# Loading own tiles and the pieces of x and u over two DMA queues instead of one, in a two-layer graph kernel

**Profiler page.** One profiled execution on the slowest core, in us unless ns is written; L12 is line 12 of the kernel. 1 busy time (PEld: TensorE's weight loads), 2 busy tenths in 40 slices (PEclk: granted clock), 3 DMA queues, 4 the chain that ended last, 5 costly groups with the idle time before them and its releaser, 6 DMA issues.

```text
span 415.0 us, 3779 instructions; the slowest of 8 cores (402.5 to 415.0 us)
## 1 busy us (share of the span) xinstructions
PE 240.2 (58%) x1304; PEld 115.0 (28%) x1304; DVE 184.9 (45%) x383; ACT 78.1 (19%) x138; POOL 131.0 (32%) x156
## 2 busy tenths in 40 slices
PE   0071286326926665953955292795965966757951
PEld 0020031003403211511521150352433533524520
DVE  0220621363331473346054336569577293349124
ACT  3042243223220632230153322030000000000000
POOL 4000046150251146222025422117537067342001
PEclk9998558665965958785796596595695989575955
DMA  8999999999999999999999999999999559965000
GB/s 179 213 219 214 222 220 257 267 266 258 263 265 253 263 265 265 265 269 264 267 264 265 271 261 278 336 354 317 336 337 268 219 145 292 336 206 156 0 0 25
DMA packets 29738, 99.81 MB, mean 241 GB/s; under 512 B 4562, under 2 KB 4818, under 8 KB 29202
## 3 DMA queue, kind: packets, MB, share of 16 engines
q0 software_dynamic: 15936, 57.02, 47.5%
q1 hardware_dynamic: 13778, 42.49, 41.9%
HBM read 99.24 MB, written 0.26 MB: 240 GB/s over the span
## 4 chain that ended last, share of the span: by engine, by line
DMA 51%; PE 13%; DVE 10%; issue 8%; another core or an unknown queue 8%; SPq 6%; POOL 2%; POOLq 0%; ACT 0%; DVEq 0%
DMA gathered_rows<-adj_part,list_of_quarters 47%; PE acc_groups L392 11%; DVE turned_rows L587 5%; DMA own_chunks<-adj_own 5%; SPq L328 4%; SPq L341 2%; PE acc_own L379 1%; POOL powered L916 1%; POOL gathered_rows L882 1%; PE end_z L423 0%; DVE in_tile L645 0%; DVE squares_and_eps L725 0%; POOLq L163 0%; DVE rsum L717 0%
## 5 line engine op out<-in xcount | busy, mean ns | idle before, releaser
L587 DVE STREAM_TRANSPOSE turned_rows<-gathered_rows 128x1024 f32<-128x1024 f32 x96 | 115.5, 1229 | 130.3 <-DMA gathered_rows<-adj_part,list_of_quarters 114.6
L882 POOL DMA_INDIRECT gathered_rows<-adj_part,list_of_quarters x96 | 91.8, 956 | 226.6 <-DVE turned_rows L587 129.8
L392 PE MATMUL acc_groups<-turned_rows,rhs_layer 128*64 128x256 f32 x768 | 114.4, 463 | 47.8 <-DVE turned_rows L587 42.3
L379 PE MATMUL acc_own<-own_chunks,rhs_layer 128*64 128x512 f32 x256 | 77.9, 736 | 46.1 <-DVE rhs_layer L576 23.5
L392 PEld LDWEIGHTS acc_groups<-turned_rows,rhs_layer 128*64 128x64 f32 x768 | 67.7, 169 | 99.0 <-DVE turned_rows L587 51.9
L528 ACT ACTIVATE x_own<-own_chunks 128x1024 bf16<-128x1024 f32 x64 | 67.6, 1056 | 145.2 <-DMA own_chunks<-adj_own 142.0
L379 PEld LDWEIGHTS acc_own<-own_chunks,rhs_layer 128*64 128x64 f32 x256 | 19.0, 161 | 77.5 <-issue 49.6
L535 ACT ACTIVATE acc_sb<-acc_groups 128x256 f32<-128x256 f32 x6 | 2.3, 383 | 169.3 <-PE acc_groups L392 130.8
L410 PE MATMUL small<-in_list,in_tile 128*128 128x112 bf16 (+4 forms) x64 | 6.2, 230 | 43.1 <-DVE in_list L650 43.1
L449 PE MATMUL acc_layer<-adj_late,hd_listed 128*64 128x512 f32 x48 | 19.6, 938 | 16.6 <-DVE hd_listed L752 16.6
L916 POOL TENSOR_TENSOR powered<-to_power,minus_half 128x4 f32<-128x4 f32 (+1 forms) x8 | 10.0, 1248 | 33.2 <-DVE to_power L727 33.1
(11 more groups left out here) (100 smaller groups left out, 105.5 us busy)
## 6 DMA issues: line engine op xcount, KB each, us to landing
own_chunks<-adj_own SPq DMA_DIRECT2D x128, 256.0 KB
own_chunks<-adj_own_own SPq DMA_DIRECT2D x4, 1024.0 KB
turned_rows<-u_tiles SPq DMA_DIRECT2D x8, 256.0 KB, 15.9
turned_rows<-x_tiles SPq DMA_DIRECT2D x8, 256.0 KB, 15.8
gathered_rows<-adj_part,list_of_quarters POOLq DMA_INDIRECT x96
x_own<-x_own SPq DMA_DIRECT2D x1, 256.0 KB, 7.5
out<-x_own SPq DMA_DIRECT2D x2, 128.0 KB, 1.8
x_listed<-x_rows,list POOLq DMA_INDIRECT x12
```

The source lines that it names most:

```text
L379: last = nc.tensor.matmul(acc_own[half * D:(half + 1) * D, :], rhs0[:, t, :], own_tile(t)[:, half * HALF:(half + 1) * HALF], start=(t == 0 ...
L392: last = nc.tensor.matmul(acc_groups[g % 2][half * D:(half + 1) * D, 0:GROUP], rhs0[:, NB * e + i, :], turned[:, u % TURN_SLOTS, i, :], st ...
L587: nc.vector.transpose(turned[:, u % TURN_SLOTS, :, Q * q:Q * (q + 1)], ring[:, m % RING, :].rearrange("p (b j) -> p b j", j=Q)).then_inc(t ...
L882: nc.gpsimd.indirect_dma_start(out=ring[:, m % RING, :], out_offset=None, in_=rows, in_offset=bass.IndirectOffsetOnAxis(ap=idx_quarter[:, ...
```

**Starting point.**

- time, 3 runs: 415.76, 423.15, 424.51 us, median 423.15 us
- profiled execution: 417.4 us, span of its slowest core 415.0 us (all cores 402.5 to 415.0 us)
- busy, share of the span: TensorE 240.2 us (58%), VectorE 184.9 us (45%), GpSimd 131.0 us (32%), ScalarE 78.1 us (19%)
- moved by DMA: 99.81 MB, mean 241 GB/s; 57.02 MB by the gathering queue, 42.49 MB by the hardware queue of SP
- chain that ended last, by engine: DMA 51%, TensorE 13%, VectorE 10%, issue 8%, SP's queue 6%
- ScalarE's pass over a tile (L528): 64 times, 1056 ns each; idle before them 145.2 us, 142.0 us of it for the own tiles' DMA
- last stretch, 330 to 415 us: DMA share 0.45, 142 GB/s

**Computes.**

```python
# x: (8192, 64), adj: (8192, 8192) sparse in value but stored dense, float32
def layer0(x, adj, u):
    keep = (u >= 0.1).astype(x.dtype)
    return adj @ (x * keep / 0.9)

def layer1(x, adj, W, b):
    a = adj + eye(8192)
    d_is = degree(a) ** -0.5              # inf -> 0
    return maximum((d_is[:, None] * a * d_is[None, :]) @ (x @ W + b), 0.0)

x = layernorm(x + layer0(x, adj, u))
x = layernorm(x + layer1(x, adj, W, b))
```

**Patch.** SP now issues quarters 0 and 1 of each chunk, and ScalarE (ACT) issues quarters 2 and 3 from its own queue. Of each piece, SP brings x for quarters 0 and 1 and u for quarters 2 and 3; ACT brings the rest. ACT issues the first five chunks and both pieces ahead of its first pass, and after that refills a slot two tiles after the one that emptied it (REFILL_BEHIND = 2), after its pass over own tile n, with n = 3, 5, ... The bytes, the DMAs' sizes and their number stay as they were. The core's own block (adj_own_own) and all other loads stay with SP.

```diff
@@ -19,6 +19,7 @@
 
 CHUNK = 2
 CHUNK_SLOTS = 5
+REFILL_BEHIND = 2
 RING = 11
 TURN_SLOTS = 2
 LATE_SLOTS = 4
@@ -311,22 +312,32 @@
 
         PLACING = 8
 
+        tiles_by_run = adj_own.rearrange("(e a b k) r -> e a b k r", e=PARTS, a=QUARTERS, k=Q)
+
+        def load_piece(engine, e, quarters, source, at, arrived):
+
+            runs = KT // PARTS // QUARTERS
+            for a in quarters:
+                tiles = slice(KT // PARTS * e + runs * a, KT // PARTS * e + runs * (a + 1))
+                engine.dma_start(staged[Q * a:Q * (a + 1), at, :].rearrange("k (r n) -> k r n", r=QUARTERS),
+                                 source[:, tiles, :].rearrange("(r k) t d -> k r (t d)", k=Q)).then_inc(arrived, 16)
+
+        def load_chunk(engine, c, quarters):
+
+            e, b = divmod(c * CHUNK, NB)
+            for a in quarters:
+                engine.dma_start(chunks[Q * a:Q * (a + 1), c % CHUNK_SLOTS, :, :],
+                                 tiles_by_run[e, a, b:b + CHUNK, :, :].rearrange("b k r -> k b r")
+                                 ).then_inc(chunk_in[c % CHUNK_SLOTS], 16)
+
         block = ctx.enter_context(nc.Block())
 
 
         @block.sync
         def _(sp):
-            tiles_by_run = adj_own.rearrange("(e a b k) r -> e a b k r", e=PARTS, a=QUARTERS, k=Q)
-
             def piece(e):
-
-                runs = KT // PARTS // QUARTERS
-                for a in range(QUARTERS):
-                    here = slice(Q * a, Q * (a + 1))
-                    tiles = slice(KT // PARTS * e + runs * a, KT // PARTS * e + runs * (a + 1))
-                    for at, source, arrived in ((2 * e, u_tiles, u_in[e]), (2 * e + 1, x_tiles, x_in[e])):
-                        sp.dma_start(staged[here, at, :].rearrange("k (r n) -> k r n", r=QUARTERS),
-                                     source[:, tiles, :].rearrange("(r k) t d -> k r (t d)", k=Q)).then_inc(arrived, 16)
+                load_piece(sp, e, range(0, QUARTERS // 2), x_tiles, 2 * e + 1, x_in[e])
+                load_piece(sp, e, range(QUARTERS // 2, QUARTERS), u_tiles, 2 * e, u_in[e])
 
             def chunk(c):
                 if c >= CHUNK_SLOTS:
@@ -336,10 +347,7 @@
                     sp.wait_ge(sized, used)
                 slot = chunks[:, c % CHUNK_SLOTS, :, :]
                 if c < CHUNKS:
-                    e, b = divmod(c * CHUNK, NB)
-                    for a in range(QUARTERS):
-                        sp.dma_start(slot[Q * a:Q * (a + 1), :, :], tiles_by_run[e, a, b:b + CHUNK, :, :].rearrange("b k r -> k b r")
-                                     ).then_inc(chunk_in[c % CHUNK_SLOTS], 16)
+                    load_chunk(sp, c, range(0, QUARTERS // 2))
                 else:
                     sp.dma_start(slot, adj_own_own[:, (c - CHUNKS) * CHUNK:(c - CHUNKS + 1) * CHUNK, :]
                                  ).then_inc(chunk_in[c % CHUNK_SLOTS], 16 * QUARTERS)
@@ -538,11 +546,35 @@
                 act.wait_ge(own_done, KT)
                 nc.scalar.activation(own_sb[:], acc_own[:], ACT.Copy).then_inc(own_evicted, 1)
 
+            def other_half(c):
+
+                if c >= CHUNK_SLOTS:
+                    used = CHUNK * (c - CHUNK_SLOTS + 1)
+                    act.wait_ge(own_done, used)
+                    act.wait_ge(sized, used)
+                load_chunk(act, c, range(QUARTERS // 2, QUARTERS))
+
+            def other_piece(e):
+                load_piece(act, e, range(QUARTERS // 2, QUARTERS), x_tiles, 2 * e + 1, x_in[e])
+                load_piece(act, e, range(0, QUARTERS // 2), u_tiles, 2 * e, u_in[e])
+
             do = {"own": own, "evict": evict, "evict own": evict_own}
+
+            other_half(0)
+            other_piece(0)
+            for c in range(1, CHUNK_SLOTS):
+                other_half(c)
+                if c == 3:
+                    for e in range(1, PARTS):
+                        other_piece(e)
 
             for kind, *args in plan:
                 if kind in do:
                     do[kind](*args)
+                if kind == "own" and args[0] >= CHUNK + REFILL_BEHIND - 1 and (args[0] + 1 - REFILL_BEHIND) % CHUNK == 0:
+                    c = (args[0] + 1 - REFILL_BEHIND) // CHUNK + CHUNK_SLOTS - 1
+                    if c < CHUNKS:
+                        other_half(c)
                 if (kind, *args) == ("own", 8):
                     act.wait_ge(wb_mixing, 1)
                     nc.scalar.activation(wb_mixed[:], mixed, ACT.Copy).then_inc(wb_made, 1)
```

**Estimate beforehand.** The prediction took the DMA engines as the bound up to about 260 us; added issues absorbed in waiting and 1 to 2 us saved on SP sum to about zero from 417.4 us: 416 us, 8 times in 10 between 399 and 426.

**Effect.** The edit saved 6.5% of the run time.

The kernel after takes 391.72 us in the median (387.31 to 396.68 us, 4 runs), against 421.0 us for the kernel before with one more run of it (415.76 to 424.51 us, 4 runs): a ratio of 0.935, with a 95% interval of 0.918 to 0.952. The profiled execution took 387.31 us, and the span of its slowest core is 385.4 us.

What follows compares the result with a forecast made beforehand.

Steps and rivals of the forecast that it cites:

- Up to about 260 us the kernel is bound by the DMA engines: Where own tiles come, alone or beside gathers, DMA share is 1.03 to 1.05 and every other engine is often idle.
- It removes no bytes, so it gains only if the same engines move more per us: In own-tile loads, half of the bytes move to another queue and none go, so only a higher engine rate gains.
- The same 16 engines will not move more: Beside gathers, two open queues gave 269 GB/s against 259 for taking turns, so the second queue hid little.
- The rival: Own loads: two queues on different halves save 11 us in the first 60, more beside gathers: 398 us; faster by over 2%: 0.33.
- ScalarE's first pass comes 1 or 2 us later: At the start, 18 issues of 0.45 us (8 us) stand ahead of the pass that began at 8.40 us.
- Refills that ScalarE issues one chunk later still keep the queues full: In own-tile refills, quarters 2 and 3 come one chunk later, leaving three chunks under way, which is enough.

**Why the prediction was wrong: the rate was taken for the engines' limit, and it was that of half of the partitions.**

**The main cause.** Before the change one queue brought the own tiles by quarters of the partitions, 0, 1, 2, 3, so at any time nearly all own writes went to partitions 0 to 63 or nearly all to 64 to 127. That ran at about 217 to 223 GB/s. The change put quarters 0 and 1 on one queue and 2 and 3 on another, so both halves are written at once, and the rate of own tiles alone (20 to 25 us) went from 221 to 299 GB/s, that of own tiles together with x and u (15 to 50 us) from 217 to 265, and that of own tiles beside gathers (100 to 250 us) from 264 to 303. The time fell from 421.0 to 391.72 us (ratio 0.935). It is not the second queue that does it: with both queues kept, but sent to the same half at the same time, the kernel took 420.17 us; with the order of one of them turned round, so that they were at different halves, 397.58 us. And with one queue alone, DMAs of 512 KB that each cover one half gave 420.46 us, and DMAs of 512 KB that each cover all partitions 373.57 us.

The trace of the kernel after bears this out within one execution. Its own tiles keep each queue on its own half, but of x and u each queue brings one half of the partitions first and then the other. Counting the packets of each queue in order (64 for a quarter of a chunk, 128 for a quarter of x or u) tells roughly which half they write. Where the two queues were at different halves, from 20 to 25 and from 40 to 45 us, 299 GB/s were moved. While the second piece of x and u came, they were at the same half for a time: from 32.5 to 35 us some 92% of the bytes went to partitions 64 to 127, and from 35 to 37.5 us some 81%, and the rate was 225 and 214 GB/s, that of the kernel before. The smaller packets are not the reason, as the first piece, with its packets of the same 2 KB, came at about 300 GB/s from 7.5 to 10 us, when the queues were at different halves. So the change as made leaves some of the gain: it deals out x and u so that the two queues can meet at one half.

The Trainium skill bears on this in the page "SBUF — State Buffer", section "Door 1: The DMA port swizzle": it states that partitions 0 to 63 reach 8 of the 16 DMA ports and 64 to 127 the other 8, with an asymptote of about 218 GB/s for eight of them. The rates agree: 217 GB/s in the kernel before and 220 with one DMA for each half. The same page of the Trainium skill, under "Can I just issue two DMAs to hit both halves?", says that two such DMAs at once gained only 6%. Here two streams at different halves gained 265/217, 22%, from 15 to 50 us, and 299/221, 35%, where own tiles came alone; the measurement decides. The transfer over all 128 partitions that the Trainium skill puts in their place there is borne out as the better way, at 292 GB/s from 15 to 50 us.

**"Up to about 260 us the kernel is bound by the DMA engines": right that DMA was the limit, wrong that the engines were.** The DMA share was 1.03 to 1.06 before, and nearly all of the gain lies in the stretch in which own tiles come: the last pass over one began at 247.3 instead of 276.1 us, with 138 us left behind it now and 139 us before. But with one queue and DMAs over all partitions the share was just as full (1.02 from 15 to 50 us, for 1.05) and 292 GB/s flowed instead of 217.

**"It removes no bytes, so it gains only if the same engines move more per us": right**, and it was the right question. Total bytes are 99.81 MB in both traces.

**"The same 16 engines will not move more": the step that failed.** The prediction argued from the stretch where gathers and own tiles share the engines. Own tiles (in part with x and u) gave 218 GB/s, gathers nearly alone 318; engines that take turns would give 259, and 269 was measured, so a second open queue seemed to hide nothing, and another one would not either. The arithmetic was sound, but it took 218 GB/s for a property of the own packets, whoever shares the engine with them. The gathers are no test of that, as each writes all 128 partitions and so is no complement to an own DMA that is at one half. Two own streams at different halves are. The sum for engines that take turns also hid that the gathers were slowed too: per megabyte they took 61.7 us of engine time (the time that their packets took, added up) beside one quarter-by-quarter queue and 51.6 us after the change. What should have made one ask is in the same figures: own tiles and gathered rows both come in packets of 4 KB, and yet one kind flowed at 218 and the other at 318 GB/s. The difference between them that the code shows is the partitions that they write.

**The rival was named and priced at about two thirds of its worth.** The prediction's other side was that one queue writes one quarter of the partitions at a time and two queues at different halves would lift that: 11 us in the first 60 and some per cent beside gathers, 398 us in all, which is 19 us less than the 417.4 of the profiled execution, where 29 were measured. The mechanism was right and its place wrong. The start gave about 4 us (ScalarE loading only ahead of its first pass: ratio 0.991, 413.87 us against 418.06), since behind the first loads the list of rows must still be made, and the first gather moved only from 56.7 to 52.3 us. Beside the gathers it was 24 us, where some per cent, 8 us, had been allowed: from the first gather to the last pass over an own tile 276.1 - 56.7 = 219.4 us before and 247.3 - 52.3 = 195.0 us after.

**"ScalarE's first pass comes 1 or 2 us later": under-sized.** It came 4.9 us later, at 13.3 instead of 8.4 us, since its 18 DMA issues took from 0.8 to 12.0 us (11.2 / 18 = 0.62 us each, not 0.45) and the table load of 1.28 us, once hidden in the wait for the first tile, stood behind them. It cost nothing visible, as TensorE's first own product waited for x and u until 22.0 us anyway (23.5 us before).

**"Refills that ScalarE issues one chunk later still keep the queues full": right, as far as can be seen.** ScalarE waits 88.5 us for TensorE before refills now, once for 26.3 us (81.5 to 107.8 us), but the window from 80 to 100 us, nearly all of it inside that longest wait, shows a DMA share of 1.03 at 308 GB/s: the other queues have work. The kernel with both queues at the same half has waits like these (97.7 us) and is level with the kernel before (ratio 1.005, at most 1.010), so they cannot have brought the gain; what they cost by themselves was not measured. There are gaps too: from 50 to 55 us the share was 0.80 and 215 GB/s flowed.

What stays open: why one half of the partitions takes no more than about 220 GB/s is not seen in these traces. The kernels that set the halves against each other differ in their reads as well: another order of quarters changes which rows of memory are read together, and with one queue it was one tile at a time against half of two. Against the reads as the cause speaks that two layouts of the tiles in memory, by quarters and tile by tile, gave 221 and 223 GB/s from 20 to 25 us as long as one half was written at a time; no kernel changed the writes and left the order of the reads alone.

**What to carry to other kernels.**

A DMA share of 1 says that the engines have packets, not that they run at their limit; compare GB/s between kinds of transfers of like packet size, and ask what the slower kind does otherwise. Loads that are cut by partition should be laid out so that each DMA covers all 128 partitions, with a copy of the data in tile order where one can be had (373.57 us here, one queue); where they must be cut, put all loads of partitions 0 to 63 on one queue and all of 64 to 127 on another. The change did so for the own tiles (391.72 us) but not for x and u. Where each queue serves both halves, the time hangs on whether they are at the same half (420.17 us) or at different ones (397.58 us). A gain in one stream can show in another: here most of it came through the gathers, which were not touched. To tell whether a second queue or what it writes brings the gain, change the order of one queue and nothing else.

**What the runs showed of the hardware.**

- One queue to one half of the partitions at a time: 217 to 220 GB/s from 15 to 50 us, with DMAs of 256 KB and of 512 KB alike (221 and 223 with own tiles alone). The same queue with 512 KB over all partitions: 292 GB/s from 15 to 50 us (323 with own tiles alone), and 322 GB/s beside gathers.
- Two queues at different halves: 259 and 265 GB/s from 15 to 50 us, 284 and 299 with own tiles alone. Two at the same half: 233 and 221.
- A stream that keeps to one half at a time also slows others that cover all partitions: with one queue beside them, a megabyte of gathers took 60.7 us of engine time while its DMAs covered one half each, and 52.3 us once they covered all partitions (100 to 200 us).
- The DMA engines' busy share was 1.05 at 217 GB/s and 1.02 at 292 GB/s.
